# A gated graph network whose states are turned by VectorE blocks and SBUF-to-SBUF transfers instead of TensorE

## The diff under test

The order of the features on partitions is changed so that feature pairs (2p, 2p+1) share a partition; the weights and biases are loaded in that order. The state is turned in two parts. VectorE transposes each 32x32 block of it in place of its own quadrant, into `h_blocks`, and SyncE then issues 16 direct transfers inside SBUF, each of 32 partitions by 1 KB, that carry the blocks to their quadrants in `h_rows`. ScalarE and VectorE make `nat_hi` and `nat_lo` from there, and the residual is added from there. The first states go the same way in the other direction (`first_blocks`, `turn_first`); only that of the very first group and the last state of all are still turned by TensorE. The order of a slot changes as well: the candidate product of the slot before comes first, then the aggregate, `u3`, `w4`, `w3` and `w5`. On VectorE the update of the state and its block transposes come ahead of the low part of the aggregate. The residual input is loaded from HBM a second time instead of being copied in SBUF, `z_gate`, `shared` and `kept_h` have one buffer instead of one for each stream, and some whole operations are split in two.

```diff
--- before.py
+++ after.py
...
+            def turn_rows(p):
+                sp.wait_ge(h_blocks_done, count(p, KC - 1))
+                for m in range(QD):
+                    for a in range(QD):
+                        sp.dma_start(h_rows[QP * m:QP * (m + 1), a, :],
+                                     h_blocks[QP * a:QP * (a + 1), m, :]).then_inc(h_landed, 16)
+            def turn_first(u, s):
+                sp.wait_ge(h0_blocks_done, KC * u)
+                for m in range(QD):
+                    for a in range(QD):
+                        sp.dma_start(h0_t[s][QP * a:QP * (a + 1), m, :],
+                                     h0_blocks[QP * m:QP * (m + 1), a, :]).then_inc(h0_landed, 16)
...
+                if not first:
+                    turn_rows(q - 1)
+                if j in (4, 5) and more:
+                    turn_first(STREAMS * i + (STREAMS + j - 4), j - 4)
+                if first:
+                    turn_first(1, 1)
+                if last_step and not first:
+                    store(STREAMS * i + back, back)
...
-                for c in range(KC):
-                    act.wait_ge(shared_mm, count(q, c))
-                    nc.scalar.activation(shared[s][:, c], z_ps[c][:], ACT.Copy).then_inc(shared_saved, 1)
+                u_next = STREAMS * i + (STREAMS + back)
+                if not first:
+                    update_cand(q - 1)
                 for c in range(KC):
                     act.wait_ge(agg_mm, count(q, c))
                     nc.scalar.activation(agg_hi[:, c], agg_ps[c][:], ACT.Copy).then_inc(agg_hi_done, 1)
-                if not first:
-                    update_cand(q - 1)
+                if first:
+                    normalise(1, 1)
+                if not last_step:
+                    for c in range(KC):
+                        act.wait_ge(h_done, count(q - 1, c))
+                        nc.scalar.activation(state_hi[back][:, c], h_t[back][:, c], ACT.Copy).then_inc(state_hi_done, 1)
+                for c in range(KC):
+                    act.wait_ge(shared_mm, count(q, c))
+                    nc.scalar.activation(shared[:, c], z_ps[c][:], ACT.Copy).then_inc(shared_saved, 1)
+                for c in range(KC):
+                    act.wait_ge(r_pre_done, count(q, c))
+                    nc.scalar.activation(r_gate[:, c], r_gate[:, c], ACT.Sigmoid,
+                                         bias=gate_bias[:, 1, c:c + 1]).then_inc(r_done, 1)
+                for c in range(KC):
+                    act.wait_ge(rh_done, count(q, c))
+                    nc.scalar.activation(rh_hi[:, c], r_gate[:, c], ACT.Copy).then_inc(rh_hi_done, 1)
...
                 z_sigmoids(0)
+                if last_step and more:
+                    first_rows_hi(u_next, back)
                 if not last_step:
-                    act.wait_ge(h_done, count(q - 1, KC - 1))
-                    state_hi_whole(h_t[back], back)
+                    act.wait_ge(h_landed, TURN * q)
+                    for b in range(GB):
+                        nc.scalar.activation(in_order(nat_hi[back][:, NC * b:NC * (b + 1)]), landed_rows(b),
+                                             ACT.Copy).then_inc(nat_hi_done, 1)
                 z_sigmoids(1)
                 if last_step and more:
-                    save_first_turned(STREAMS * i + (STREAMS + back), back)
-                    first_state_hi(STREAMS * i + (STREAMS + back), back)
...
+                    act.wait_ge(h0_landed, TURN * u_next)
+                    first_state_hi(back)
...
+            def blocks_of_h(p, s):
+                for c in range(KC):
+                    dve.wait_ge(h_done, count(p, c))
+                    nc.vector.transpose(h_blocks[:].rearrange("p m (r j k) -> p k r m j", r=RC, k=KC)[:, c],
+                                        by_quadrant(h_t[s][:, c])).then_inc(h_blocks_done, 1)
             def slot(q, j, i, first, more):
                 s, t = place(j)
                 back, back_t = place(j - 1)
                 last_step = back_t == STEPS - 1
+                if not first:
+                    update(q - 1, back)
+                    blocks_of_h(q - 1, back)
                 for c in range(KC):
                     dve.wait_ge(agg_hi_done, count(q, c))
                     nc.vector.tensor_tensor(agg_lo[:, c], agg_ps[c][:], agg_hi[:, c].bitcast(F32),
                                             ALU.subtract).then_inc(agg_lo_done, 1)
-                if not first:
-                    update(q - 1, back)
-                old = h0_t[s] if t == 0 else h_t[s]
-                def r_sum(c):
+                if not last_step:
+                    for c in range(KC):
+                        dve.wait_ge(state_hi_done, count(q + 1, c))
+                        nc.vector.tensor_tensor(state_lo[back][:, c], h_t[back][:, c],
+                                                state_hi[back][:, c].bitcast(F32),
+                                                ALU.subtract).then_inc(state_lo_done, 1)
+                if first:
+                    first_blocks(1, 1)
+                if j in (4, 5) and more:
+                    dve.wait_ge(h0_landed, TURN * (STREAMS * i + (STREAMS + j - 5)))
+                    first_blocks(STREAMS * i + (STREAMS + j - 4), j - 4)
+                def old(c):
+                    return first_state(s, c) if t == 0 else by_quadrant(h_t[s][:, c])
+                for c in range(KC):
                     dve.wait_ge(r_mm, count(q, c))
                     dve.wait_ge(shared_saved, count(q, c))
-                    nc.vector.tensor_tensor(r_pre[:, c], r_ps[c][:], shared[s][:, c], ALU.add).then_inc(r_pre_done, 1)
-                if not last_step:
-                    state_lo_whole(q + 1, h_t[back], back)
-                r_sum(0)
+                    nc.vector.tensor_tensor(r_gate[:, c], r_ps[c][:], shared[:, c], ALU.add).then_inc(r_pre_done, 1)
+                for c in range(KC):
+                    dve.wait_ge(r_done, count(q, c))
+                    nc.vector.tensor_tensor(by_quadrant(r_gate[:, c]), by_quadrant(r_gate[:, c]), old(c),
+                                            ALU.mult).then_inc(rh_done, 1)
+                if j in (2, 3) and more:
+                    layernorm_stats(j - 2, i + 2)
+                    dve.wait_ge(stats_done, STREAMS * i + j + 1)
+                dve.wait_ge(rh_hi_done, count(q, KC - 1))
+                nc.vector.tensor_tensor(rh_lo[:], r_gate[:], rh_hi[:].bitcast(F32), ALU.subtract).then_inc(rh_lo_done, 1)
+                if j in (2, 3) and more:
+                    layernorm_mean_var(j - 2)
                 if last_step and more:
-                    state_lo_whole(q + 1, h0_t[back], back)
-                r_sum(1)
-                if not first and last_step and more:
-                    add_residual(STREAMS * i + back, q - 1, back, i)
+                    first_rows_lo(q + 1, back)
                 if not last_step:
                     for b in range(GB):
                         dve.wait_ge(nat_hi_done, count(q + 1, b))
-                        part = slice(NC * b, NC * (b + 1))
-                        nc.vector.tensor_tensor(nat_lo[back][:, part], agg_ps[b][:].rearrange("p (c d) -> p c d", c=NC),
-                                                nat_hi[back][:, part].bitcast(F32),
+                        nc.vector.tensor_tensor(in_order(nat_lo[back][:, NC * b:NC * (b + 1)]), landed_rows(b),
+                                                in_order(nat_hi[back][:, NC * b:NC * (b + 1)].bitcast(F32)),
                                                 ALU.subtract).then_inc(nat_lo_done, 1)
                 for c in range(KC):
-                    dve.wait_ge(r_done, count(q, c))
-                    nc.vector.tensor_tensor(rh[:, c], r_gate[:, c], old[:, c], ALU.mult).then_inc(rh_done, 1)
+                    dve.wait_ge(z_done, count(q, c))
+                    nc.vector.tensor_tensor(by_quadrant(kept_h[:, c]), by_quadrant(not_z[:, c]), old(c),
+                                            ALU.mult).then_inc(kept_done, 1)
+                if last_step and not first:
+                    dve.wait_ge(residual_loaded[back], 16 * i + 16)
+                    dve.wait_ge(h_landed, TURN * q)
+                    for b in range(GB):
+                        mine = in_order(x_out[back][:, NC * b:NC * (b + 1)])
+                        nc.vector.tensor_tensor(mine, landed_rows(b), mine, ALU.add).then_inc(out_done, 1)
                 if last_step and more:
-                    first_rows_lo(q + 1, back)
-                if more and j in (2, 3):
-                    layernorm_stats(j - 2, i + 2)
-                    dve.wait_ge(stats_done, STREAMS * i + (STREAMS + j - 1))
-                dve.wait_ge(rh_hi_done, count(q, KC - 1))
-                nc.vector.tensor_tensor(rh_lo[:], rh[:], rh_hi[:].bitcast(F32), ALU.subtract).then_inc(rh_lo_done, 1)
-                keep_part_of_h(q, s, old)
-                if not first and last_step and not more:
```

(201 more changed lines are left out.)

162 lines of the change are left out of this document (57 added, 105 removed).

## What the kernel has to compute

```python
h = jnp.maximum(_layernorm(x, axis=-1), 0.0)
h_0 = h
for _ in range(3):
    a_in = jnp.einsum('nm,bmd->bnd', in_mat, h)
    a_out = jnp.einsum('nm,bmd->bnd', out_mat, h)
    av = jnp.concatenate([a_in, a_out], axis=-1)
    z = jax.nn.sigmoid(_lin(av, w3_w, w3_b) + _lin(h, u3_w, u3_b))
    r = jax.nn.sigmoid(_lin(av, w4_w, w4_b) + _lin(h, u3_w, u3_b))
    hv = jnp.tanh(_lin(av, w5_w, w5_b) + _lin(r * h, u5_w, u5_b))
    h = (1.0 - z) * h + z * hv
out = x + h
```

## The kernel as it stood

| | |
|---|---|
| time, median of 3 runs | 889.32 us (888.95 to 890.05) |
| span of the profiled execution | 885.5 us |
| TensorE busy | 868.6 us (98%) |
| VectorE busy | 598.5 us (68%) |
| ScalarE busy | 569.5 us (64%) |
| GpSimd busy | 27.4 us (3%) |
| HBM traffic | 22 GB/s |

### Its profile

One profiled execution on the slowest core, in us unless ns is written; L12 is line 12 of the kernel. 1 busy time (PEld: TensorE's weight loads), 2 busy tenths in 40 slices (PEclk: granted clock), 3 DMA queues, 4 the chain that ended last, 5 costly groups with the idle time before them and its releaser, 6 DMA issues.

```text
span 885.5 us, 12317 instructions
## 1 busy us (share of the span) xinstructions
PE 868.6 (98%) x4569; PEld 733.2 (83%) x4569; DVE 598.5 (68%) x902; ACT 569.5 (64%) x926; POOL 27.4 (3%) x73
## 2 busy tenths in 40 slices
PE   5999999999999999999999999999999999999997
PEld 4888888888888888888888888888888888888885
DVE  5567666676577666767676776767766677666666
ACT  6666666666665676556765577656675667666653
POOL 2000000010000100000000000000000000000000
PEclk9999999999999999999999999999999999999999
DMA  6000022000220002200021000300012000110001
GB/s 225 25 1 1 1 72 71 0 0 0 71 71 0 0 0 71 71 0 0 0 85 57 0 0 4 114 24 0 0 47 95 0 0 0 47 47 1 1 1 48
DMA packets 20881, 27.71 MB, mean 31 GB/s; under 512 B 890, under 2 KB 18052, under 8 KB 20868
## 3 DMA queue, kind: packets, MB, share of 16 engines
q1 hardware_dynamic: 20324, 26.75, 8.6%
q10 hardware_dynamic: 544, 0.79, 0.3%
HBM read 10.75 MB, written 8.39 MB: 22 GB/s over the span
## 4 chain that ended last, share of the span: by engine, by line
PE 97%; DVE 1%; DMA 1%; ACT 0%; issue 0%; DVEq 0%; SPq 0%
PE z_ps L576 10%; PE z_ps L582 10%; PE z_ps L578 10%; PE cand_ps L578 10%; PE cand_ps L576 10%; PE cand_ps L582 10%; PE agg_ps L612 5%; PE r_ps L576 5%; PE agg_ps L616 5%; PE r_ps L578 5%; PE agg_ps L613 5%; PE r_ps L582 5%; PE agg_ps L632 5%; PE agg_ps L642 1%; DMA rows_u<-in_L_gnn_u_w_dram 1%
## 5 line engine op out<-in xcount | busy, mean ns | idle before, releaser
L480 DVE TENSOR_TENSOR agg_lo<-agg_ps,agg_hi 128x512 fp32r<-128x512 f32 x96 | 66.4, 692 | 92.9 <-ACT agg_hi L347 92.9
L335 ACT ACTIVATE cand<-cand_ps,gate_bias 128x512 f32<-128x512 f32 x96 | 66.2, 690 | 73.7 <-PE cand_ps L582 73.7
L347 ACT ACTIVATE agg_hi<-agg_ps 128x512 fp32r<-128x512 f32 x96 | 57.7, 601 | 71.7 <-PE agg_ps L616 71.7
L489 DVE TENSOR_TENSOR r_pre<-r_ps,shared 128x512 f32<-128x512 f32 x96 | 66.0, 687 | 48.9 <-PE r_ps L582 46.8
L612 PE MATMUL agg_ps<-adj_hi,nat_hi 128*128 128x256 f32 x384 | 98.6, 279 | 0.0
L613 PE MATMUL agg_ps<-adj_lo,nat_hi 128*128 128x256 f32 x384 | 98.4, 279 | 0.0
L440 DVE TENSOR_TENSOR state_lo<-h_t,state_hi 128x1024 fp32r<-128x1024 f32 x48 | 58.8, 1226 | 53.9 <-ACT state_hi L326 53.9
L452 DVE TENSOR_TENSOR z_cand<-z_gate,cand 128x512 f32<-128x512 f32 x96 | 66.2, 690 | 37.2 <-ACT cand L335 37.2
L354 ACT ACTIVATE z_gate<-z_ps,gate_bias 128x512 f32<-128x512 f32 x96 | 66.2, 689 | 38.7 <-PE z_ps L582 37.5
L372 ACT ACTIVATE r_gate<-r_pre,gate_bias 128x512 f32<-128x512 f32 x96 | 69.3, 722 | 28.7 <-DVE r_pre L489 28.7
L387 ACT ACTIVATE rh_hi<-rh 128x512 fp32r<-128x512 f32 x96 | 59.2, 632 | 42.9 <-DVE rh L508 42.9
(11 more groups left out here) (89 smaller groups left out, 1876.6 us busy)
## 6 DMA issues: line engine op xcount, KB each, us to landing
x_in<-in_x_dram SPq DMA_DIRECT2D x16, 512.0 KB, 3.5
x_kept_rows<-x_in SPq DMA_DIRECT2D x16, 512.0 KB, 3.8
out_dram<-out_rows SPq DMA_DIRECT2D x15, 512.0 KB, 2.9
rows_w<-in_L_gnn_w_w_dram SPq DMA_DIRECT2D x2, 512.0 KB, 6.6
rows_w<-in_L_gnn_w_w_dram ACTq DMA_DIRECT2D x1, 512.0 KB, 6.3
rows_u<-in_L_gnn_u_w_dram SPq DMA_DIRECT2D x2, 256.0 KB, 6.9
out_dram<-out_rows SPq DMA_DIRECT2D x2, 256.0 KB, 2.2
rows_adj<-in_adj_dram ACTq DMA_DIRECT2D x1, 256.0 KB, 3.9
```

Of the source, the lines that this page charges most:

```text
L335: nc.scalar.activation(cand[:, c], cand_ps[c][:], ACT.Tanh, bias=gate_bias[:, 2, c:c + 1]).then_inc(cand_done, 1)
L480: nc.vector.tensor_tensor(agg_lo[:, c], agg_ps[c][:], agg_hi[:, c].bitcast(F32), ALU.subtract).then_inc(agg_lo_done, 1)
L489: nc.vector.tensor_tensor(r_pre[:, c], r_ps[c][:], shared[s][:, c], ALU.add).then_inc(r_pre_done, 1)
```

## Timing with the edit

The edit cost 8.3% of the run time.

The changed kernel takes 962.84 us (962.07 to 963.62), the kernel before 889.32 us; the ratio is 1.0826, 95% interval 1.081 to 1.0841. It is 73.5 us slower where 46 us less was forecast.

The account below looks back on a forecast made before the run. TensorE was taken to bound the kernel, busy 868.6 of 885.5 us. The measured 889.3 us less 54 us of transposes gave 835 us, plus 8 us of new waits 843 us, range 832 to 873 us.

Parts of the forecast that it names:

- 62 sets of eight transposes at 0.87 us: On TensorE: 47 sets in slots that follow another and 15 of first states go, 54 us, all on the path.
- feared waits for the low part of the aggregate: On VectorE, queued behind state update and block transposes: about 1 us late in one slot in six, 8 us in all.
- The price of the issue: On the 16 transfers of a slot: 0.24 us each, 4 us, up to 8 us at a large transfer's rate.
- The landing: Of the 16 transfers of a slot, after their issue: about 4 us.
- the deadline: In each slot: rows land at 15 to 19 us, the next aggregate wants their parts at 19.6 us, so it just fits.
- block transposes might take twice as long: On VectorE, with strided output: one way to 1.6 us of wait a slot, about 912 us; slower had chance 0.10.
- The rival: Transfers landing 4 us later than reckoned: every slot waits 1.6 us, 77 us over 48 slots, about 912 us; slower 0.10.

## Looking back

### Why the prediction was wrong

**Taking the transposes from TensorE was worth about what was said.** The forecast took 62 sets of eight transposes at 0.87 us, 54 us in all, to lie on the path, and came to 835 us without new waits; for new waits of TensorE for VectorE it added 8 us. With the 16 transfers of a slot replaced by a single copy of the same 512 KB and all else of the change kept (the blocks then stay in their quadrants, and the state is not turned), the kernel took 838.2 us, 50.5 us less than the kernel before in the same comparison (888.7 us). TensorE's busy time fell as much, from 868.6 to 818.1 us. Of the feared waits for the low part of the aggregate 0.2 us were left. Where the other 3.5 us of the 54 went is not shown.

**The main cause of the slowdown is the issue of 16 small transfers, one behind the other, on SyncE's queue in every slot.** Each holds the queue for 0.59 us plus 0.04 to the next, 10.0 us a set and 752 transfers in all. The chain of waits lies on that queue for 53% of 961.8 us, 44% on these transfers and 9% on those of the first states. The single copy, which held the queue for 0.48 us and landed 2.9 us after its issue began, brought 962.8 down to 838.2 us: 124.6 us in 47 slots, 2.7 us a slot. A quarter of the bytes in each of the 16 left the issue at 591 ns and changed the time by 0.4%. Issuing six of the 16 from ScalarE's queue gave 850.3 us with the whole result computed, 4.3% faster than the kernel before.

**The price of the issue was too low, but this alone did not break the forecast.** The forecast put "16 x 0.24 = 4 us" on it, up to 8 us, from a transfer of a few hundred bytes at the start of the program. The 0.24 us was the lowest issue there: the other bias rows took up to 0.36 us, the loads of 512 KB 0.37 to 0.47 us and once 0.83 us, and the copies inside SBUF, the nearest relatives of the new transfers, 0.5 us. It is 10.0 us, outside the bound. The landing was sized too high in turn, about 4 us where it is 1.8 us. The two errors nearly cancel: from the complete blocks to the landed rows the forecast had 8 to 12 us, and the trace has 9.4 + 1.8 = 11.2 us.

**The step that failed is the deadline.** The forecast had the blocks ready 7 us after the head of a slot (the start of its first product), the rows landed at 15 to 19 us, and the rows wanted at 19.6 us, when TensorE's next aggregate reads them, and concluded "it just fits". That followed one consumer and not the queues. ScalarE makes `nat_hi` from the landed rows in program order ahead of the second pair of update sigmoids and of the next tanh, the tanh feeds the update, the update feeds the block transposes, and these start the next set of issues. In the slots that do not normalise, VectorE's own work on the landed rows stands ahead of the next update and closes the same loop. So a late landing delays the next blocks, and the sum of the loop must stay below the 16.8 us that TensorE needs. With 9.4 us of issues, 1.8 us of landing and 9.1 us of ScalarE and VectorE it is 20.3 us in a slot that also normalises, and 18.1 to 18.6 us in the others, but for one of each round. In that one a set of rows was ready at 491.7 us and could be issued only from 494.8 us, behind a first state's 16 transfers and a store: 20.9 us.

The trace has the blocks and the rows late. This is the first product of a slot in the kernel after:

```profile
441.82 0.40 PE L576 MATMUL cand_ps<-rh_hi,u_hi 128*128 128x512 f32 x1
```

Its blocks were complete 11.8 us later (at 453.6 us) and its rows landed 23.0 us later (at 464.8 us), against the 7 us and the 15 to 19 us of the forecast. With the single copy the blocks were there after 6.4 and 7.5 us in the two slots read: the forecast's 7 us holds for a slot that no landing delays. Its own prices for issue and landing, 8 to 12 us, put into the loop beside the 9.1 us, would have given 17 to 21 us, an estimate, and shown the danger. The same sum with the single copy is 2.9 + 9.1 = 12.0 us, well below 16.8 us, and there TensorE was 98% busy. That the issues cost the time is shown by the runs; how the program order closes the loop is read from the chain, and no run changed that order.

**VectorE was not the cause.** The forecast feared that the block transposes might take twice as long. One transpose of 128x512 took 0.69 us, as taken from another operation of that size. The page "Vector Engine (DVE) Microarchitecture Reference" of the Trainium skill, section "The reshape front-end and per-opcode configuration", says of the `TRANSPOSE` mode that it sustains one element per cycle and lane, and the trace agrees in so far as it has the transpose at the 0.69 us of the elementwise operations on as many elements. TensorE did wait 36.6 us for `agg_lo` in the changed kernel, but 0.2 us once the issues were gone, with VectorE's 671 us untouched. Leaving the two block transposes of a slot out (the state is then not turned) gave 41.6 us and left the kernel at 921.3 us: VectorE's operations count as terms of the loop, not by its load.

**The rival was named but underrated.** "That the 16 transfers land 4 us later than reckoned" would have given 912 us, and "slower" had one chance in ten. Counted from the slot's head the rows did land 4 us later than its upper 19 us, but not because the transfers took longer than its bound: the blocks came 4.8 us late, since the loop handed the delay on from slot to slot. The rival's 1.6 us of wait a slot was 2.7 us.

**What a page says of it.** The Trainium skill, page "DMA: Bandwidth & Descriptors", section "Issuing engines are not separate DMA queues", holds that starting DMAs from several engines only saves the sequencer's time to initiate them, "which is usually small relative to the DMA itself". The first half agrees: only issue time was saved, and the landing stayed at 1.8 to 1.9 us. The second does not hold here, where a set takes 10.0 us to issue and 1.8 us to land, and the saving from issuing six of the 16 on ScalarE's queue was 112.5 us.

What stays open: how the 0.59 us depends on the number of partitions of a transfer, and whether another program order would open the loop with all transfers on one queue. Neither was tried. Moving `nat_hi` behind the next tanh would hardly be enough, since VectorE's work on the landed rows stands ahead of the next update as well.

### What to carry to other kernels

Count transfers, not bytes: many small transfers on one queue cost their number times the issue time, and that time is to be measured for this shape issued back to back, not taken from a lone small one. When work moves from a full engine to idle ones, follow the new chain around through each engine's program order until it meets itself, and compare the whole loop with the slot; a deadline at one consumer is not slack. Where the wait named on the full engine points at another compute engine, go back two or three releasers before blaming it.

### What the runs showed of the hardware

- A transfer of 32 partitions inside SBUF held the issuing queue for 0.591 us with 1 KB a partition and for 0.591 us with 256 bytes a partition; one of 128 partitions by 4 KB held it for 0.48 us. More bytes and more partitions did not cost more issue time in these three shapes.
- 16 transfers issued by SyncE and ScalarE at the same time kept their pace: medians of 0.592 and 0.615 us an issue.
- The landing of 32 KB took 1.8 us, that of 8 KB 1.7 us, that of 512 KB in one piece 2.9 us, each from the start of its issue.
- A block transpose (32x32 blocks) of 128x512 in fp32 on VectorE took 0.69 us, as an elementwise operation of that size.
